# Reordering the first blocks, the squares and the last sums of two attention layers on eight cores

### What does this kernel compute?

```python
def _L1_conv_ref(x, W):            # _L2_conv_ref is the same with its own W
    t = einsum('bhwc,cd->bhwd', x, W).reshape(B, hw, C)
    xf = x.reshape(B, hw, C)
    xn = xf * rsqrt(maximum(sum(xf * xf, axis=-1, keepdims=True), EPS))
    sim = einsum('bic,bjc->bij', xn, xn)          # 4096 x 4096 per image, symmetric
    sim = power(relu(sim), 2.0)
    y = einsum('bij,bjc->bic', sim, t)
    return y.reshape(B, H, Wd, C)

# x: (2, 64, 64, 64)
x = x + _L0_conv_ref(_gn(x), ...)                 # 3x3 convolution
x = x + _L1_conv_ref(_gn(x), L1_conv_W)           # attention layer 0 of the kernel
x = x + _L2_conv_ref(_gn(x), L2_conv_W)           # attention layer 1 of the kernel
x = x + _L3_conv_ref(_gn(x), ...)                 # gated block
```

### Which lines change?

In the first two columns of blocks the order becomes: all first-half keys against the first queries, then against the second ones, then the rest as before. The SP queue issues the moves of the first half's queries ahead of the moves of the second half's keys. All squares but that of step 0 are computed by ScalarE. Similarities run two blocks ahead up to the eighth step and three from the ninth on, so that the ninth issues two blocks. The last turned and direct sums of a layer are made in two halves of 256 columns, the second half in bank 0, and VectorE adds each half and takes its statistics when it is complete.

```diff
--- before.py
+++ after.py
@@ -60,15 +60,19 @@
     for g in range(0, GROUPS, COLUMNS):
         own = range(g, g + COLUMNS)
         inner = [(a, q) for a in own for q in own if q <= a]
-        inner.sort(key=lambda block: (g > 0 and block[0] == block[1], block[1]))
-        order += inner + [(a, q) for a in range(g + COLUMNS, GROUPS) for q in own]
+        if g:
+            inner.sort(key=lambda block: block[0] == block[1])
+            order += inner + [(a, q) for a in range(g + COLUMNS, GROUPS) for q in own]
+        else:
+            order += [(a, q) for q in own for a in range(q, CHUNKS)]
+            order += [(a, q) for a in range(CHUNKS, GROUPS) for q in own]
     return order
 
 
 BLOCKS = blocks_in_order()
 STEPS = len(BLOCKS)
 TURNED = [step for step, (a, g) in enumerate(BLOCKS) if a != g]
-AHEAD = 3
+AHEAD, MORE_AHEAD = 2, 8
 TURN_LAG = 2
 R_SLOTS, P_SLOTS, Q_SLOTS, TURN_SLOTS = 3, 4, 3, 4
 PAIRS = (0, 2)
@@ -85,8 +89,13 @@
     return sum(k < step for k in TURNED)
 
 
+def similar_until(step):
+
+    return min(step + AHEAD + (step >= MORE_AHEAD), STEPS - 1) + 1
+
+
 def squared_by_dve(step):
-    return not is_turned(step)
+    return step == 0
 
 
 def steps_done(kind, layer, step, others=False):
@@ -127,6 +136,8 @@
     return PARTIALS[to[1]][1] if to[0] == "z" else to[1]
 
 
+LAST_TO = ("y", GROUPS - 1)
+LAST_BANKS = (Y_BANKS[(GROUPS - 1) % len(Y_BANKS)], PAIRS[0])
 LAST_ADDED = {group_of(to): to for added in EMPTIED for to in added}
 FIRST_KEYS = {a: step for step, (a, g) in reversed(list(enumerate(BLOCKS)))}
 FIRST_QUERIES = {g: step for step, (a, g) in reversed(list(enumerate(BLOCKS)))}
@@ -317,6 +328,7 @@
         s_ready, relu_done, sq_done, whole_ready, quads_turned, pv_done, turned_used, x_added, y_used, z_used = (
             sem(n) for n in ("s_ready", "relu_done", "sq_done", "whole_ready", "quads_turned", "pv_done", "turned_used",
                              "x_added", "y_used", "z_used"))
+        last_half_summed = sem("last_half_summed")
         turned = [sem(f"turned{i}") for i in range(TURN_SLOTS)]
 
 
@@ -371,14 +383,15 @@
 
 
             for layer in range(LAYERS):
+                for i in range(1, CHUNKS):
+                    own = chunk(i)
+                    sp.wait_ge(lo_ready[0], layer * CHUNKS + i + 1)
+                    sp.dma_start(XR[C:HC, own], XS[0:C, own]).then_inc(queries_moved[i], 16)
+                    sp.dma_start(XR[0:C, own], XS[C:HC, own]).then_inc(queries_moved[i], 16)
                 for i in range(CHUNKS):
-                    own, cols = chunk(i), chunk(CHUNKS + i)
+                    cols = chunk(CHUNKS + i)
                     sp.wait_ge(hi_ready[1], layer * CHUNKS + i + 1)
                     sp.dma_start(XS[0:C, cols], XR[C:HC, cols]).then_inc(keys_moved[i], 16)
-                    if i >= 1:
-                        sp.wait_ge(lo_ready[0], layer * CHUNKS + i + 1)
-                        sp.dma_start(XR[C:HC, own], XS[0:C, own]).then_inc(queries_moved[i], 16)
-                        sp.dma_start(XR[0:C, own], XS[C:HC, own]).then_inc(queries_moved[i], 16)
                     sp.wait_ge(lo_ready[1], layer * CHUNKS + i + 1)
                     sp.dma_start(XR[0:C, cols], XS[C:HC, cols]).then_inc(queries_moved[CHUNKS + i], 16)
                 for step in TURNED:
@@ -723,17 +736,18 @@
                     relu = Rr[at % R_SLOTS]
                     nc.vector.tensor_tensor(Pp[at % P_SLOTS], relu, relu, ALU.mult).then_inc(whole_ready, 1)
 
-                def add_to_image(group, bank, freed, part):
+                def add_to_image(group, bank, freed, part, within=slice(0, BANK)):
 
                     nonlocal added
-                    rows, cols = half_of(group // CHUNKS), chunk(group % CHUNKS)
+                    first = group % CHUNKS * BANK
+                    rows, cols = half_of(group // CHUNKS), slice(first + within.start, first + within.stop)
                     dve.wait_ge(x_added, added)
                     ins = nc.vector.scalar_tensor_tensor(
-                        out=X[rows, cols], in0=PS[part * C:(part + 1) * C, bank, :],
+                        out=X[rows, cols], in0=PS[part * C:(part + 1) * C, bank, within],
                         scalar=y_unscale[rows, layer:layer + 1], in1=X[rows, cols], op0=ALU.mult, op1=ALU.add)
                     ins.then_inc(x_added, 1)
                     added += 1
-                    if part:
+                    if part and freed is not None:
                         dve.wait_ge(x_added, added)
                         dve.sem_inc(freed, 1)
 
@@ -750,10 +764,22 @@
                 def statistics(n):
                     return nc.vector.bn_stats(bn[:, n, :], X[:, SHARED_COLS[n]])
 
+                def add_last_halves():
+                    for n, within in enumerate(WITHIN_HALVES):
+                        if n == 0:
+                            dve.wait_ge(last_half_summed, layer + 1)
+                        else:
+                            wait_summed(dve, layer, LAST_TO)
+                        for part in range(2):
+                            add_to_image(GROUPS - 1, LAST_BANKS[n], y_used if n else None, part, within)
+                        dve.wait_ge(x_added, added)
+                        ins = statistics(CHUNKS - 1 + n)
+                    return ins
+
                 for step in range(STEPS):
                     if squared_by_dve(step):
                         whole_square(step)
-                    else:
+                    if is_turned(step):
                         turn_quads(step)
                     if (layer, step) == (0, 1):
                         output_scales()
@@ -763,14 +789,16 @@
                         split_gate()
                     for to in EMPTIED[step]:
                         group = group_of(to)
+                        if to == LAST_TO:
+                            link(add_last_halves())
+                            continue
                         if to[0] == "z":
                             add_partial(to[1])
                         else:
                             add_sums(group)
                         if group >= CHUNKS and LAST_ADDED[group] == to:
                             dve.wait_ge(x_added, added)
-                            ins = statistics(group - CHUNKS)
-                link(statistics(CHUNKS))
+                            statistics(group - CHUNKS)
 
 
             group_norm(LAYERS + 2)
@@ -1012,13 +1040,39 @@
                                  keys, start=(first and jj < 2), stop=(last and jj >= STEP_TILES - 2))
                     ins.then_inc(turned_used, 1)
 
-                for step in range(STEPS + TURN_LAG):
-                    for similar in range(0 if step == 0 else step + AHEAD, min(step + AHEAD + 1, STEPS)):
+                def last_sums():
+
+                    turned_step, step = STEPS - 1 - TURN_LAG, STEPS - 1
+                    n, at = nth_turned(layer, turned_step), layer * STEPS + step
+                    wait_turned(pe, n)
+                    wait_bank("turned", turned_step, LAST_TO)
+                    wait_squared(pe, layer, step)
+                    pe.wait_ge(relu_done, (layer + 1) * STEPS * 2)
+                    tiles = BANK // HALVES // 128
+                    for half_bank, (bank, cols) in enumerate(zip(LAST_BANKS, WITHIN_HALVES)):
+                        for jj in range(STEP_TILES):
+                            half, tile = values_of(BLOCKS[turned_step][1], jj)
+                            keys = Pt[n % TURN_SLOTS].rearrange(
+                                "p (q j k r) -> p j k q r", q=QUADS, j=STEP_TILES, r=QUAD)[:, jj]
+                            ins = mm(PS[half_of(jj % 2), bank, cols].rearrange("p (k q r) -> p k q r", q=QUADS, r=QUAD),
+                                     TW[:, half, tile, :], keys[:, half_bank * tiles:(half_bank + 1) * tiles],
+                                     start=(jj < 2), stop=False)
+                        if half_bank:
+                            ins.then_inc(turned_used, 1)
+                        for jj in range(STEP_TILES):
+                            half, tile = values_of(BLOCKS[step][0], jj)
+                            ins = mm(PS[half_of(jj % 2), bank, cols], TW[:, half, tile, :],
+                                     Pp[at % P_SLOTS][:, jj * BANK + cols.start:jj * BANK + cols.stop], start=False,
+                                     stop=(jj >= STEP_TILES - 2))
+                        ins.then_inc(pv_done if half_bank else last_half_summed, 1)
+
+                for step in range(STEPS - 1):
+                    for similar in range(similar_until(step - 1) if step else 0, similar_until(step)):
                         similarities(similar)
                     if is_turned(step - TURN_LAG):
                         turned_sums(step - TURN_LAG)
-                    if step < STEPS:
-                        weighted_sums(step)
+                    weighted_sums(step)
+                last_sums()
```

### What does the profiler show before the change?

The page is one execution under the profiler, slowest core; times in us unless marked ns, Lnnn a source line. Parts: engine busy times, 40 slices in busy tenths (PEclk is TensorE's granted clock), DMA queues, the critical chain, the costliest instruction groups (busy, mean ns, idle before and its releaser), DMA issues.

```text
span 459.6 us, 5463 instructions; the slowest of 8 cores (457.2 to 459.6 us)
## 1 busy us (share of the span) xinstructions
PE 433.4 (94%) x2072; PEld 169.8 (37%) x2072; DVE 380.9 (83%) x307; ACT 271.7 (59%) x262; POOL 32.0 (7%) x38
## 2 busy tenths in 40 slices
PE   7988789999999999999899699999999999999896
PEld 6476223333333333333267223333333333333253
DVE  3778399988899998879978398988898898889975
ACT  1427587677647875477036597666737876478024
POOL 4203600000000000000002700000000000000000
PEclk8899799999999999999999799999999999999989
DMA  8400259898852888548600348988862888638700
GB/s 204 130 1 13 69 102 217 229 211 189 194 141 40 233 212 205 136 100 206 152 1 6 75 98 216 222 205 190 197 156 44 212 212 214 143 76 213 171 1 23
DMA packets 37433, 65.00 MB, mean 141 GB/s; under 512 B 4832, under 2 KB 7200, under 8 KB 37408
## 3 DMA queue, kind: packets, MB, share of 16 engines
q1 hardware_dynamic: 37408, 64.66, 59.3%
HBM read 3.83 MB, written 0.26 MB: 9 GB/s over the span
## 4 chain that ended last, share of the span: by engine, by line
PE 73%; DVE 12%; DMA 4%; ACT 4%; issue 3%; POOL 2%; SPq 2%; DVEq 0%; ACTq 0%
PE PS L993 22%; PE PS L1011 20%; PE PS L962 12%; PE PS L963 10%; DVE Pq L713 6%; DVE X L731 3%; PE PS L848 3%; DMA turned_P<-Pq 2%; PE PS L889 2%; PE PS L812 2%; ACT P L520 2%; DMA X<-in_x_dram 1%; POOL XR L431 1%; SPq L391 1%; ACT R L511 1%
## 5 line engine op out<-in xcount | busy, mean ns | idle before, releaser
L713 DVE STREAM_TRANSPOSE Pq<-P 128x2048 f32<-128x2048 f32 x56 | 224.7, 4043 | 34.6 <-ACT P L520 30.3
L511 ACT ACTIVATE R<-PS 128x1024 f32<-128x1024 f32 x144 | 140.2, 1024 | 109.7 <-PE PS L963 104.0
L993 PE MATMUL PS<-P,TW 128*64 128x512 f32 x576 | 138.5, 602 | 5.1 <-DVE P L724 5.1
L962 PE MATMUL PS<-XS 128*128 128x512 f16 x288 | 112.6, 391 | 9.4 <-DMA XR<-XS 7.8
L963 PE MATMUL PS<-XR,XS 128*128 128x512 f16 x288 | 111.7, 388 | 0.0
L1011 PE MATMUL PS<-turned_P,TW 128*64 128x512 f32 x448 | 109.9, 612 | 1.7 <-DMA turned_P<-Pq 1.7
L520 ACT ACTIVATE P<-R 128x2048 f32<-128x2048 f32 x56 | 107.1, 1913 | 0.0
L731 DVE SCALAR_TENSOR_TENSOR X<-PS,y_unscale,X 64x512 f32<-64x512 f32 x80 | 60.1, 751 | 15.5 <-PE PS L993 7.0
L993 PEld LDWEIGHTS PS<-P,TW 128*64 128x64 f32 x576 | 39.9, 137 | 85.7 <-issue 77.4
L962 PEld LDWEIGHTS PS<-XS 128*128 128x128 f16 x288 | 28.4, 99 | 92.4 <-issue 47.4
L1011 PEld LDWEIGHTS PS<-turned_P,TW 128*64 128x64 f32 x448 | 28.4, 139 | 60.9 <-issue 57.4
(11 more groups left out here) (106 smaller groups left out, 161.4 us busy)
## 6 DMA issues: line engine op xcount, KB each, us to landing
turned_P<-Pq SPq DMA_DIRECT2D x224, 256.0 KB, 4.7
turned_P<-in_strips_dram SPq DMA_DIRECT2D x3, 512.0 KB, 11.4
XR<-XS SPq DMA_DIRECT2D x20, 64.0 KB, 2.0
X<-in_x_dram SPq DMA_DIRECT2D x4, 256.0 KB, 4.2
turned_P<-in_strips_dram SPq DMA_DIRECT2D x1, 640.0 KB, 8.5
XS<-XR SPq DMA_DIRECT2D x8, 64.0 KB, 1.9
out_dram<-X SPq DMA_DIRECT2D x4, 64.0 KB, 2.0
placed<-in_placed_dram SPq DMA_DIRECT2D x1, 224.5 KB, 8.4
```

Of the source, the lines that this page charges most:

```text
L511: nc.scalar.activation(Rr[at % R_SLOTS][:, e * 2 * BANK:(e + 1) * 2 * BANK], PS[:, bank:bank + 2, :].rearrange("p z n -> p (z n)"), ACT.Re ...
L713: nc.vector.transpose(Pq[n % Q_SLOTS].rearrange("p (b j k r) -> p k j b r", b=QUADS, j=STEP_TILES, k=STEP_TILES), Pp[at % P_SLOTS].rearran ...
L962: mm(PS[:, bank, :], keys, XS[:, queries], start=True, stop=False)
L993: ins = mm(PS[half_of(jj % 2), Y_BANKS[g % len(Y_BANKS)], :], TW[:, half, tile, :], Pp[at % P_SLOTS][:, jj * BANK:(jj + 1) * BANK], start= ...
```

### How fast was the old version?

| what | value |
|---|---|
| time, median of 3 runs | 462.37 us (461.34 to 463.06) |
| the profiled execution | 461.75 us, span of its slowest core 459.6 us |
| PE (TensorE) busy | 433.4 us, 94% of the span |
| DVE (VectorE) busy | 380.9 us, 83% |
| ACT (ScalarE) busy | 271.7 us, 59% |
| chain that ended last | PE 73%, DVE 12%, DMA 4%, ACT 4%, issue 3% |
| L713 DVE transposes | 56, 4043 ns each |
| L724 DVE squares | 16, 2385 ns each |
| L520 ACT squares | 56, 1913 ns each |

### What did the forecast say?

TensorE has no gaps in most of each attention layer, so gains come only where it stands still, at start and end: 3.4 plus 2.6 us, 6 us a layer, 12 us for two layers, giving 450.5 us, range 446 to 456.5.

### What happened to the run time?

New time over old: 0.9831, so faster.

The changed kernel takes 454.56 us (453.17 to 454.73), the kernel before 461.94 us beside it: a ratio of 0.9831, 95% interval 0.9802 to 0.9859. That is 7.4 us faster, inside the range of the prediction and 4 us short of its centre. The profiled execution took 454.73 us, its slowest core 452.5 us. Now and then an execution falls into a slower state, in which one die is granted a lower clock; such times are left out everywhere here.

What follows compares the result with a forecast made beforehand.

Steps and rivals of the forecast that it cites:

- The term for the end: Layer's end: last diagonal squares on idle ScalarE, last transpose ending at 435.7 against 437.2; 3 us a layer, counted as 2.6.
- The latency at the start: Layer's start: without waiting for moved queries, first transpose near 258.4 (before 263.66), its products used near 269.9 (before 275.19).
- the worth of that latency: Layer's start: earlier use of the first transpose, less about 1.8 us for one block of similarities, gains about 3.4 us.
- the way to a slower time: First steps, both layers: transposed products with 2 us slack come 3 us late in five: about 468 us; slower, chance 0.03.
- their term: Last sums of a layer: the halves hide about 1 us of additions and statistics.

### Why was the prediction right, and where its sum was off?

**Direction and mechanism were right.** The forecast was 450.5 us (446 to 456.5) from gains at the start and the end of each attention layer; 454.56 us was measured, against 461.94 before. The main cause is the end of each layer: from a point that both kernels share (the first of two direct sums with no turned sums between them) to its last statistics it took 88.7 to 89.6 us before and 86.1 to 86.6 us after. Squares of the last diagonal blocks had held VectorE, and TensorE had waited 2.20 us for them. With those squares put back on VectorE and all else changed, the kernel took 460.78 us and that stretch was 89.3 to 89.4 us again. With the old start and only squares and halves changed, it took 457.55 us: 4.7 us of the gain belong to the end, about 3 us to the start.

**The term for the end held.** It was put at 3 us a layer and counted as 2.6; core 6 gave 3.16 and 2.98 us. The last transposed block's landing did become what ends last, with a short wait of 1.55 us, and the clock held. That the block landed as soon after its transpose as before was assumed and came out, but it was in part luck, as the paragraph on the halves tells.

**The latency at the start held.** The first transposed block was forecast to be used 21.3 us after the first similarity; it was used after 21.1 to 21.6 us, against 25.4 to 26.7 before.

**The step that failed is the worth of that latency: 3.4 us a layer.** It counted the earlier use less the one block of similarities not yet done (its own figures give 3.5), and took TensorE to go on at full speed behind the wait. Core 6 gained 1.54 and 1.29 us. TensorE, with one block less to work on, waited 2.62 us for the block, and the two groups of eight products after it took 2.78 and 2.80 us where such groups take 1.94 and 1.89: from 268 to 269.5 us it was granted 0.50 of its 2.4 GHz, the lower level of 1.2. It reached the next turned sums after 7.1 us (266.11 to 273.22) where a step takes 5.4, so 1.7 us went there, and 0.4 us more to the wait for relu in the step that issues two blocks. With ten products of ones in that wait, the same groups took 1.94 and 1.89 us and the kernel 452.38 us, though the block came no earlier (in layer 0 later). The cores show it without a change, too: after the wait, core 6 was granted 0.79 of the clock over 8 us and core 1 all of it, and core 1 was 1.5 us faster from the first similarity of layer 1 to the shared point. These are the windows of 266 to 274 us in the changed kernel:

```profile
core 1: us, PE busy (x) PEld busy (x) DVE busy (x) ACT busy (x) POOL busy (x), PEclk, DMA share, GB/s
...
266.00:274.00 8.00, 8.00 (x38) 2.63 (x35) 1.69 (x1) 3.77 (x4) 0.00 (x0) 1.00 0.70 175
...
core 6: us, PE busy (x) PEld busy (x) DVE busy (x) ACT busy (x) POOL busy (x), PEclk, DMA share, GB/s
...
266.00:274.00 8.00, 7.89 (x28) 2.51 (x30) 1.00 (x1) 1.93 (x3) 0.00 (x0) 0.79 0.89 221
```

The Trainium skill's page "TensorE: Matmul & The Clock Gate" (section "HAM oscillation — how this bites in real kernels") tells of a kernel whose waits for DMAs, longer than those here, throttle TensorE, so that the work after each wait starts cold. By that, the sums after a wait have to be priced at the lower level, 1.2 GHz in place of 2.4. This case agrees in part: behind waits of 2.4 to 3.0 us four of the eight cores in layer 0 and seven in layer 1 were granted 0.79 to 0.81 over 8 us, and the others 1.00.

**The 4 us between centre and result** add up on core 6: the start gave 4.0 us less than the 6.8 counted for two layers, the end 0.9 more than 5.2, and 1.9 us went outside both stretches, ahead of the first similarity and behind the last statistics, where the change alters nothing.

**The shorter lead cost time.** The prediction named late transposed blocks with two blocks ahead as the way to a slower time, and put them 3 us late in five steps. Its 468 us does not follow from that: on top of its 450.5, ten times 3 us would make 480, or 460.5 after the 2 us of slack that it allowed each. In the changed kernel only the first block of a layer was late. But the lead was no part of the gain: with three blocks ahead in all steps and everything else as changed, the kernel took 446.89 to 450.20 us, the first use came after 21.2 to 22.2 us, and the start gained about 5 us a layer. One more block fills the wait, and on nearly every core the clock then holds.

**The halves were worth more than their term, and in part by luck.** They were put at about 1 us a layer. With whole last sums and all else as changed, the first layer's end rose by 0.7 us, near the term, but the kernel took 459.74 us beside 454.80 us of the changed one. The rest was in the second layer: on core 1 TensorE waited 2.3 us for the last transposed block in place of 1.4, and was granted 0.81 of its clock over the 9 us there. With whole sums that block landed 7.5 to 9.15 us after its moves were issued, on every core with a 16 KB transfer of the profile's kind "instruction" in the midst of them; in the changed kernel it landed after 7.0 to 7.4 us, with none there. So most of the 4.9 us goes with where such a transfer falls in the two programs, which the forecast did not weigh. That the transfer is the cause is read from the traces; no run moved it alone. Squares on ScalarE alone gave only 1.7 us (460.49 us), with the same late block in the second layer, and halves with squares on VectorE gave nothing at the end.

### What carries over to other kernels?

When data come earlier, count what the engine will have left to do until they come: a wait moved forward is also a wait lengthened, and behind it TensorE may run at half its clock for some microseconds. Before a lead is shortened to bring a first result forward, check in the trace that the lead stands before it at all; here it did not, and the longer lead was what covered the wait. Split a last sum only when the engine that empties it is free by then. And when the worth of one part is measured by taking it out, check whether the rest of the program stayed in step: here another length of program went with transfers in other places, and these weighed more than the part.

### What did the runs show of the hardware that was not expected?

A wait of about the same length lowered TensorE's clock on some cores and not on others of the same run: 2.62 us on core 6 (0.79 granted over the next 8 us), 2.82 us on core 1 (1.00). A run of products of ones inside the wait, 2.39 us of it, with 0.64 us left idle, kept the clock up and made the cores alike to within 0.6 us.

A single 16 KB transfer of the kind "instruction", beginning 5.0 to 5.6 us into the move of the last transposed block, goes with a landing 7.5 to 9.15 us after issue on 16 of 16 cores, against 7.0 to 7.4 us without it.

Parts did not add up: squares alone gave 1.7 us, removing the halves cost 4.9 us and removing the squares 6.2 us, out of 7.4 us in all. Such a late block is in the first two of these figures.
